# A clamp moved from VectorE to ScalarE, GpSimd's work a unit ahead, and high parts behind the reciprocal

**Trace summary.** One profiled execution on the slowest core, in us unless ns is written; L12 is line 12 of the kernel. 1 busy time (PEld: TensorE's weight loads), 2 busy tenths in 40 slices (PEclk: granted clock), 3 DMA queues, 4 the chain that ended last, 5 costly groups with the idle time before them and its releaser, 6 DMA issues.

```text
span 670.2 us, 6171 instructions
## 1 busy us (share of the span) xinstructions
PE 569.2 (85%) x2030; PEld 381.1 (57%) x2030; DVE 539.0 (80%) x626; ACT 393.6 (59%) x466; POOL 259.0 (39%) x189
## 2 busy tenths in 40 slices
PE   3888987880578888798789999887999899999998
PEld 1335332530354545464468888665788666688886
DVE  4999999979999999999878789888998978511113
ACT  5236325677998899969566785374678547111111
POOL 3785765470000000002157686566798553100000
PEclk9899988995679798999979999996999899999999
DMA  8000000011000000000132010115211011500001
GB/s 271 22 0 1 16 31 16 1 47 35 17 12 12 13 12 12 12 1 16 49 109 79 16 56 24 64 48 158 78 36 43 17 47 48 170 19 0 1 1 63
DMA packets 16383, 28.03 MB, mean 42 GB/s; under 512 B 2464, under 2 KB 4000, under 8 KB 16352
## 3 DMA queue, kind: packets, MB, share of 16 engines
q1 hardware_dynamic: 16352, 27.65, 12.5%
HBM read 19.25 MB, written 8.39 MB: 41 GB/s over the span
## 4 chain that ended last, share of the span: by engine, by line
PE 26%; DVE 22%; issue 14%; POOL 8%; ACT 7%; DMA 0%; DVEq 0%; POOLq 0%; ACTq 0%
PE ps_u L1143 9%; PE ps_d L1184 8%; DVE ring L1377 8%; PE ps_g L1143 8%; ACT ring L698 3%; DVE ring L1409 2%; POOL packed L1077 2%; DVE wl L1382 2%; POOL km_rounds L1065 2%; ACT L901 1%; POOL packed L1081 1%; DVE s_rounds L1270 1%; DVE s_rounds L1261 1%; DVE ps_u L1252 1%; DVE packed L679 1%
## 5 line engine op out<-in xcount | busy, mean ns | idle before, releaser
L698 ACT ACTIVATE ring<-packed,lut_in,lut_d 128x1536 f32<-128x1536 uint8 (+1 forms) x104 | 144.2, 1460 | 14.7 <-DVE ring L1377 14.7
L1143 PE MATMUL ps_g<-xh,wh 128*128 128x512 f32 x144 | 63.7, 442 | 52.1 <-DVE wl L1382 43.5
L1057 POOL TENSOR_SCALAR ek_rounds<-kb_rounds 128x512 f32<-128x512 f32 x16 | 26.5, 1655 | 160.7 <-DMA kb_rounds<-in_k 159.5
L1377 DVE COPY_PREDICATED ring<-packed,ring 128x3072 f32<-128x3072 uint8 (+1 forms) x26 | 81.0, 3121 | 0.8 <-PEq L220 0.8
L1252 DVE TENSOR_TENSOR ps_u<-act_h,ps_u 128x512 f32<-128x512 f32 x35 | 24.2, 690 | 68.8 <-PE ps_u L1143 66.8
L940 ACT ACTIVATE hh<-ps_u 128x512 fp32r<-128x512 f32 x35 | 20.9, 597 | 90.7 <-DVE ps_u L1252 90.7
L1143 PEld LDWEIGHTS ps_g<-xh,wh 128*128 128x128 f32 x144 | 29.7, 206 | 68.5 <-DVE wl L1382 50.2
L901 ACT ACT_TABLE_LOAD x52 | 66.7, 1283 | 0.9
L1143 PE MATMUL ps_u<-xh,wh 128*128 128x512 f32 x144 | 59.4, 413 | 2.9 <-DVE hl L1257 2.9
L1143 PE MATMUL ps_g<-xh,wl 128*128 128x512 f32 x144 | 61.5, 427 | 0.0
L1143 PE MATMUL ps_g<-xl,wh 128*128 128x512 f32 x144 | 61.5, 427 | 0.0
(11 more groups left out here) (235 smaller groups left out, 1393.9 us busy)
## 6 DMA issues: line engine op xcount, KB each, us to landing
kb_rounds<-in_k SPq DMA_DIRECT2D x16, 256.0 KB, 2.6
packed<-in_idx SPq DMA_DIRECT2D x11, 192.0 KB, 2.3
kb_first<-in_k SPq DMA_DIRECT2D x8, 256.0 KB, 5.1
xb_first<-in_x SPq DMA_DIRECT2D x8, 256.0 KB, 5.3
base_rounds<-in_x SPq DMA_DIRECT2D x8, 256.0 KB, 3.1
xs_rounds<-x_scratch SPq DMA_DIRECT2D x8, 256.0 KB, 2.8
y<-xs_rounds SPq DMA_DIRECT2D x8, 256.0 KB, 2.1
xs_rounds<-in_x SPq DMA_DIRECT2D x8, 256.0 KB, 2.7
```

Of the source, the lines that this page charges most:

```text
L698: return nc.scalar.activation(dst, bit0, ACT.Identity, bias=v["lut_in"][:, 2 * n:2 * n + 1], scale=v["lut_d"][:, n:n + 1])
L1057: G.tensor_scalar(ek[u % 2], kb[u % 2], KMAX, None, ALU.min).then_inc(S["k_capped"], 1)
L1143: ins = nc.tensor.matmul(out, w[at][:, a], m[:, c, :], start=c == 0 and n == 0, stop=c == CC - 1 and n == 2)
L1377: V.copy_predicated(even, mask[:, None, :].to_broadcast([P, 2, mask.shape[1]]), odd).then_inc(pairs_done, 1)
```

**Timings so far.**

| | us |
|---|---|
| median of 3 runs (670.37 to 674.19) | 672.03 |
| the profiled execution | 671.98 |
| its span | 670.2 |
| PE busy in the span | 569.2 |
| DVE busy | 539.0 |
| ACT busy | 393.6 |
| POOL busy | 259.0 |

**Reference program.**

```python
def bi_wkv(r, k, v, w, u, time_emb):                  # k and v are the same tensor here
    decay = exp(-exp(w)) * (0.5 + 0.5 * tf)           # tf: sigmoid of a sum, one per batch
    ek = exp(minimum(k, 30.0)); ekv = ek * v
    # nf, df: forward scans  a = a * decay + ekv,  b = b * decay + ek;  nb, db: backward
    euk = exp(minimum(u + k, 30.0))
    num = nf + nb - ekv + euk * v
    den = df + db - ek + euk
    return sigmoid(r) * (num / maximum(den, 1e-08)) * (0.8 + 0.2 * tf)

x = x + experts(bi_wkv(x, k, k, w0, u0, cond))        # top 8 of 64, softmax weights
x = x + (silu(h @ gate.T) * (h @ up.T)) @ down.T      # h = bi_wkv(x, k, k, w1, u1, cond)
```

**Change tried.** In stage one DVE's `guard` goes. ACT makes the clamp as a Relu of (sum - 1e-8) out of PSUM into `den`, gives Ln the 1e-8 back as its bias, and adds it to `den` by an Identity in place; the two constants are columns of a new tensor `least`, set by POOL. So ACT's chain of a unit is Relu, Ln, Identity, Exp, and POOL's Newton product waits for `den_full` too. POOL's cap and product `ev` of a unit are issued a unit earlier (`cap`, `lift`), behind the `ekv` product and ahead of the gate of layer 0. All first loads of k go ahead of those of x. The decay constants are made ahead of the second cap of k, which goes behind the first two scans, and ACT makes the `eu` of unit 1 ahead of its `ek`.

In the rounds `finish` is split into `quotient` and `ratio`, with a place for steps between them (.25); high parts due at .25 are issued right behind the reciprocal. Tiles 15 and 27 are taken a part earlier and tile 21 a part later, silus move with them, and gates, tanh, low parts, the residual sums and two of PE's small steps change their places.

```diff
-            load(k, kb, k_first, 0, 0)
-            load(x, xb, x_first, 0, 0)
-            for c in range(1, CC):
+            for c in range(CC):
                 load(k, kb, k_first, 0, c)
+            for c in range(CC):
                 load(x, xb, x_first, 0, c)
...
-                act.wait_ge(S["den_ready"], u + 1)
+
+                act.wait_ge(S["den_sum"], u + 1)
                 if u >= NQ:
                     act.wait_ge(S["newton"], u - NQ + 1)
                     act.wait_ge(S["quotient"], u - NQ + 1)
-                nc.scalar.activation(rec[q][:, :], den[q][:, :], ACT.Ln).then_inc(S["ln_done"], 1)
+                nc.scalar.activation(den[q][:, :], ps_den[u % 2][:, :], ACT.Relu,
+                                     bias=least[:, 0:1]).then_inc(S["den_ready"], 1)
+                act.wait_ge(S["den_ready"], u + 1)
+                nc.scalar.activation(rec[q][:, :], den[q][:, :], ACT.Ln, bias=least[:, 1:2]).then_inc(S["ln_done"], 1)
                 act.wait_ge(S["ln_done"], u + 1)
+                nc.scalar.activation(den[q][:, :], den[q][:, :], ACT.Identity,
+                                     bias=least[:, 1:2]).then_inc(S["den_full"], 1)
                 nc.scalar.activation(rec[q][:, :], rec[q][:, :], ACT.Exp, scale=-1.0).then_inc(S["recip_done"], 1)
...
+            cap(0)
+            lift(0)
+            for u in range(U):
+                if u >= 1:
+                    refine(u - 1)
                 if chunk_at(u + 1):
                     weigh(*chunk_at(u + 1))
+                if u + 1 < U:
+                    cap(u + 1)
+                if u + 1 < U:
+                    lift(u + 1)
                 if u >= 1:
                     gate_base0(u - 1)
...
-                guard(u)
...
-    XHI_AT = ((2, 2, 2, 2), (24, 24, 24, 24), (48, 48, 48, 48))
-    XLO_AT = ((2, 2, 2, 3), (25, 25, 24.5, 25), (49, 49, 48.5, 48.75))
+    XHI_AT = ((2, 2, 2, 2), (24.25, 24.25, 24.25, 24), (48.25, 48.25, 48.25, 48))
+    XLO_AT = ((2, 2, 2, 3), (24.25, 25, 25, 25), (48.25, 49, 49, 48.75))
...
                 if u >= 1:
-                    finish(u - 1)
+                    quotient(u - 1)
+                mix_steps(3 * u + .25)
+                if u >= 1:
+                    ratio(u - 1)
```

More of the change, by code:

```diff
@@ L186, in block_first @@
         v[n] for n in "x k x1_dram rw rb ebh ebl ident u_in ps_dec osc2 base1 xh xl".split())
-    ps_a, k_first, x_first = (v[n] for n in "ps_a k_first x_first".split())
+    ps_a, k_first, x_first, least = (v[n] for n in "ps_a k_first x_first least".split())
     ps_den, ps_num, ps_mix = [v["ps_g"], v["ps_u"]], v["ps_d"][0:2], v["ps_d"][2:4]
@@ L330, in _ @@
             constants_act(nc, v, act)
+            act.wait_ge(v["pool_consts"], 5)
             ek_of(0, 0)
             eu_of(0)
+            eu_of(1)
             ek_of(0, 1)
-            eu_of(1)
             sigmoid_x(0)
@@ L420, in lower, with lift @@
                                                 ALU.subtract).then_inc(S["x_lo"], 1)
-            constants_pool(nc, v, pool)
-            weigh(0, 0)
-            for u in range(U):
+            def lift(u):
                 r, i, c, layer = unit(u)
                 q = u % NQ
-                if u >= 1:
-                    refine(u - 1)
-                pool.wait_ge(S["e_ready"], u + 1)
-                nc.gpsimd.tensor_scalar(eu[q][:, :], eu[q][:, :], EXP_KMAX, None, ALU.min).then_inc(S["e_capped"], 1)
                 pool.wait_ge(S["e_capped"], u + 1)
@@ L435, in _, with cap @@
                 nc.gpsimd.tensor_tensor(ev[q][:, :], eu[q][:, :], kb[r][c][:, :], ALU.mult).then_inc(S["lifted"], 1)
-                if u in HALVED:
-                    pool.wait_ge(S["num_scans"], 2 * (u + 1))
-                    nc.gpsimd.tensor_tensor(fn[q][:, 0:T - 1], fn[q][:, 0:T - 1], bn[q][:, 0:T - 1],
-                                            ALU.add).then_inc(S["num_half"], 1)
+            def cap(u):
+                q = u % NQ
+                pool.wait_ge(S["e_ready"], u + 1)
+                nc.gpsimd.tensor_scalar(eu[q][:, :], eu[q][:, :], EXP_KMAX, None, ALU.min).then_inc(S["e_capped"], 1)
+            constants_pool(nc, v, pool)
+            weigh(0, 0)
+            cap(0)
[3 more added lines that the diff above has]
+                    refine(u - 1)
                 if chunk_at(u + 1):
                     weigh(*chunk_at(u + 1))
+                if u + 1 < U:
+                    cap(u + 1)
+                if u + 1 < U:
+                    lift(u + 1)
                 if u >= 1:
@@ L621, in _ @@
             cap(0, 0)
-            cap(0, 1)
             constants_dve(nc, v, dve, late=False)
@@ L631, in _ @@
                 scan_pair(ek[c], fd[q], bd[q], d, S["den_scans"])
+                if u == 0:
+                    cap(0, 1)
                 dve.wait_ge(S["ekv_ready"], r * CC + c + 1)
@@ L1017, in _ @@
                     reciprocal_of(u - 1)
+                for r1, c1 in due(XHI_AT, part + .25):
+                    input_high(r1 + 1, c1)
                 if p == 1 and 1 <= u < U:
@@ L1286, in numerator, with quotient @@
                                        op0=ALU.mult, op1=ALU.add).then_inc(S["num_full"], 1)
-            def finish(u):
+            def quotient(u):
                 r, i, c, layer = unit(u)
@@ L1293, in finish, with ratio @@
                                        op0=ALU.mult, op1=ALU.mult).then_inc(S["quotient"], 1)
+            def ratio(u):
+                r, i, c, layer = unit(u)
                 dve.wait_ge(S["quotient"], u + 1)
```

38 lines of the change are left out of this document (18 added, 20 removed).

**After the run.** Change in run time: -2.3%.

| | before | after |
|---|---|---|
| median, us | 671.38 (670.37 to 674.19) | 656.54 (655.84 to 657.65) |
| ratio, 95% interval | | 0.977 (0.975 to 0.980) |
| profiled execution, us | 671.98 | 656.75 |
| its span | 670.2 | 655.0 |
| start of the weights (first predicated copy) | 152.74 | 140.95 |

The changed kernel is 14.8 us faster by the medians and 15.2 by the two profiled executions; the forecast was 17.7, with 654.3 us and a range of 648 to 663. Where the two executions gain on each other can be followed by the steps that every hidden tile has: the start of DVE's product `take` (L1252 before, L1260 after).

What follows compares the result with a forecast made beforehand. DVE's own work was taken to bound stage one, and PE, which should never pause, the rounds. Stage one's 12.5 us and the rounds' 5.2 came off 671.98, giving 654.3 us; own range 650 to 658.5, stated low 648 and high 663.

Steps and rivals of the forecast that it cites:

- Clamp and waits: Stage one: taking the clamp off DVE saves 9.6 us, and 4.1 us of waiting for PE's sum with it.
- POOL in layer 0: Stage one, layer 0: POOL's 6.6 us a unit exceeds DVE's 5.84; units 2 and 3 lose 1.0 us, from 0 to 3.
- Contention: Stage one: with POOL fuller, one more of DVE's eight caps is lengthened; 1.1 us lost, from 0 to 5.8.
- The last unit: End of stage one: leaves ahead of ScalarE's chain lose 2.3 us, clamp's 0.6 buys nothing, faster mixing regains 1.4.
- Tile 27: Rounds: tile taken before unit 12's denominator, shortening PE's pause before 529.73 and keeping its clock; gain 3.1 us.
- The last handover: Rounds, last hidden turn's input: earlier high parts and chunk 0's low part shorten PE's stops; gain 2.1 us.
- The first handover: Rounds, near 456 us: same edit, but DVE's quotient meets POOL's low parts and tile 15 costs 0.9; 0, from -2 to +1.5.
- (1): Rival: the rounds give nothing or lose up to 3 us; 659.5 to 662.5 us, chance 0.2.
- (2): Rival: POOL and DVE get in each other's way, all eight caps taking 1.50 us; about 660 us, chance 0.12.
- (3): Rival: ScalarE's chain plus POOL's product come too late, every ratio waits, 2 us more per unit; about 666 us, chance 0.04.
- (4): Rival: PE loses its clock in stage one after pauses of some 2 us; over 700 us, chance 0.03.
- (5): Rival: more gain in the rounds, where PE's pauses still hold over 8 us; 648 to 650 us, chance 0.06.

Runs made afterwards that it cites:

- run 5: The kernel before with only the new start (k loads first, decay constants ahead of the second cap): 669.39 us, ratio 0.996.
- run 1: The new stage one alone, with all tables of the rounds as in the kernel before: 659.51 us, ratio 0.981.
- Runs 3 to 5: On run 1, POOL's cap and product no longer a unit ahead: 666.71 us; on run 1, clamp back on DVE: 672.43 us; the third is run 5.
- run 7: The changed kernel once more, nothing altered, as a base for others: 655.99 us, ratio 0.976.
- run 12: The changed kernel with all low parts of both handovers in the rounds made by DVE, none by POOL: 653.83 us, ratio 0.973.
- run 11: The changed kernel with ScalarE making two leaves ahead of the last unit's chain and three behind, instead of three and two: 655.90 us, ratio 0.976.
- run 6: The kernel before with one number changed, tile 27 taken at part 38 instead of 39: 668.75 us, ratio 0.998.
- run 8: The changed kernel with high and low parts of the last hidden turn's input placed as before: 657.01 us, ratio 0.978.
- run 9: The changed kernel with DVE making all four low parts of the last handover and POOL none: 655.25 us, ratio 0.976.
- run 2: The kernel before with only the change's edits to the rounds: 667.03 us, ratio 0.993.
- run 10: The changed kernel with low parts of chunks 0 and 3 made earlier at the first handover: 657.44 us, ratio 0.979.

**Why the prediction was right, and where it missed.**

The forecast was 17.7 us, the two profiled executions differ by 15.2. Of the 2.5 between them 0.7 lies in stage one, 1.5 in the rounds up to tile 33 (2.1 too much for the last handover, against 0.8 found at the first), and 0.3 behind tile 33, where no cause is shown.

- **The start** (3.0): 3.06 us in the rows, 3.0 in run 5. Right.
- **Clamp and waits** (9.6 + 4.1): the sum of stage one was right (12.5 forecast, 11.8 in the profiled execution, 12.5 by the medians of run 1), the account of it was not. It gave the clamp its 9.6 us and said that POOL's new order costs nothing and removes the waits. Runs 3 to 5 show two edits that hold each other up: without POOL ahead ScalarE's clamp sits in a loop of 6.9 us, and without the clamp moved POOL ahead costs 3. The term "nothing new" for POOL's move was the wrong step; the sum came out because the other edit stood beside it. Of the 4.1 us of waits the start alone already removes about 1 (3.2 are left in run 5).
- **The chain of four** (2.7): 25.84 to 28.55 is 2.71. The four take 0.69, 0.72, 0.72 and 0.61.
- **POOL in layer 0** (1.0): ratios wait 0.81 in unit 3 and 0.35 in unit 5, 1.2 together. The size is right, though the one wait is over the 0.5 that was named as its sign, and unit 3 takes 6.61 us.
- **Contention** (1.1): mis-sized and misplaced. The eight caps fell from 6.2 to 5.1 us. But the first four gates rose from 2.6 to 3.6, the last one from 0.7 to 1.6 (so in most traces; 0.69 in those of runs 7 and 12, where PE's mixing ends later and POOL is done by then), and two steps of the router's top eight by 1.3, so 3.2 us are lost and 1.1 gained, net 2.1. The weights begin 0.9 us later than forecast (140.95 for 140), as much as the last gate at 138.56 is too long; in the other traces of the same stage one they begin at 139.2 to 139.9, so that the forecast's 140 lies inside what the one kernel does.
- **The last unit** (2.3 and 0.6 lost, 1.4 regained): the leaves do stand ahead, and the ratio is at 132.17 as forecast, 11.35 behind its unit's first scan where it was 9.31. The net came out too: without the clamp's 0.6, which the 9.6 had counted as saved, it is 0.9 lost, and from the last unit's first scan to the weights it is 20.13 us for 19.20. But the reason is another, and this is luck. PE's mixing ends 16.2 to 16.3 us behind that scan in the kernel before, after, and in run 11, so the late ratio cost nothing and nothing was regained from it; the 0.9 is the last gate, 1.55 beside POOL instead of 0.69.
- **Tile 27** (3.1): 3.1 from tile 26 to 31, and 2.8 of it by run 6. Right, with the pause a little shorter than forecast (0.84 for about 1.1) and the clock at 1.00.
- **The last handover** (2.1): this step failed. It measured 0.0 (run 8). The forecast saw high parts no longer behind silu and table load, and the first low part two steps earlier. Both happened. What it didn't see is that the silu now stands behind high parts and table load (553.41), and PE's first gate waits for that silu, whose bank it needs; and that the turn's input is complete only with chunk 3. Its gate on DVE took 1.57 beside POOL's low parts before and takes 1.60 now; its ratio, 0.69 before, now meets them too and takes 1.75, and it stands behind the low part of chunk 0 (1.78). The gate so begins 1.4 us later behind the take of tile 31 (14.61 for 13.17), and PE stops at 557.92 for chunk 3. Three pauses of 2.13 us together (0.90, 0.20, 1.03) stand where there were two of 2.04 (1.38, 0.66). With POOL idle (run 9) 0.6 to 0.7 of the 2.1 comes back, so the meeting with POOL is a part of the failure and the rest, the pause on the silu among it, no run has taken back. A step that hands its place over has to be followed too: the order of ScalarE around part 48 showed the silu moving back, and I had only asked who moves forward.
- **The first handover** (0, from -2 to +1.5): between tiles 10 and 16 1.2 us are lost (0.9 was put on taking tile 15 earlier), 1.0 is regained by tile 20 and 1.1 more by tile 22, +0.8 in all. In run 7 it is -0.1 and in run 9, with the same edit there, -0.9. Inside its bounds.
- **Rivals.** (1) didn't come about as a whole, but the handover fits it. (2), contention of POOL and DVE, is real at a price of 1 to 3 us, mostly at gates, top eight and ratio and less at the caps. (3) was refuted by the rows (plain units of 5.84). (4): the granted clock from 20 to 46 us rose from 0.93 to 1.00, but the low clock came back elsewhere in stage one, at 58.41 to 60.28 and 105.35 to 108.50 (0.91 from 100 to 120 us). Its argument, that the length of the pause decides between the two levels, doesn't hold. PE's timeline in run 7:

```profile
58.34 1.12 PE L473 MATMUL ps_u<-fd_first,ident 128*128 128x512 f32 x2 [1.61 <-DVE bd_first L559]
...
121.35 2.00 PE L473 MATMUL ps_u<-fd_first,ident 128*128 128x512 f32 x2 [1.61 <-DVE bd_first L559]
```

The same pause of 1.61 us stands ahead of a pair at full clock and of one at the low one, and at 58.41 in the kernel after, again behind 1.61, the pair took 2.08. (5) needed more from the handovers; run 12 took some of it, 653.8, with an edit that isn't in the change, and stays short of the 648 to 650.

What makes traces of the same code differ can be seen in part. Between tiles 16 and 22 the lead grows by 2.0 us in run 2 and in the kernel after, and by 1.2 in run 7, where PE's granted clock is 0.66 from 414 to 419 us; at the same place of the kernel after, from 415 to 420, it is 1.00. In stage one the kernel after loses 0.9 of its 1.7 us to run 10 at one cap beside POOL (67.27, 1.32 us, where run 10's at 67.18 takes 0.39); in run 7 the low clock at 121.35 puts the end of PE's mixing at 17.95 behind the scan instead of 16.26. Left open is what puts the low clock and the meetings with POOL in one place or another; no run holds them fixed.

**What to carry to other kernels.**

When a step moves from one engine to another, follow the loop that it closes from start to start, not by durations: each of four steps added 0.06 to 0.26 us to its duration, and the four together made 6.9 us a unit of 6.3. When an order is turned round so that one step is earlier, ask which step is now behind it and who waits for that one. And before giving work to POOL to relieve DVE, look at what DVE does in that very stretch: here a ratio or gate with both inputs in SBUF lost about a microsecond to a POOL instruction beside it (1.55 to 1.75 us for 0.69), so DVE may be faster doing the work itself.
